# Second attention: the order in which the sync engine issues stores and loads of the relative terms

### What does this kernel compute?

```python
def _L0_attn_ref(x, Wq, Wk, Wv, Eq, Ek, Ev):      # x: (4, 128, 512), 16 heads of 32
    r = jnp.arange(S)
    rel = jnp.clip(r[:, None] - r[None, :], -MAX_DIST, MAX_DIST) + MAX_DIST
    ...
    q, k, v = (proj(Wq), proj(Wk), proj(Wv))
    a_q = Eq[rel]
    a_k = Ek[rel]
    a_v = Ev[rel]
    content = jnp.einsum('bhld,bhmd->bhlm', q, k)
    rel_k = jnp.einsum('bhld,lmd->bhlm', q, a_k)
    rel_q = jnp.einsum('bhmd,lmd->bhlm', k, a_q)
    pos_pos = jnp.einsum('lmd,lmd->lm', a_q, a_k)
    logits = (content + rel_k + rel_q + pos_pos) * scale
    attn = jax.nn.softmax(logits, axis=-1)
    out = jnp.einsum('bhlm,bhmd->bhld', attn, v) + jnp.einsum('bhlm,lmd->bhld', attn, a_v)
    ...
x = x + _L0_attn_ref(_layernorm(x, axis=-1), ...)
```

### Which lines change?

The stores and loads are the same, each with the same waits; only their order on the sync engine differs. With S for a store and L for a load (kind, group), before: S0 S1 S2 S3 L00 S4 S5 L10 S6 S7 L01 S8 S9 L11 S10 S11 L02 S12 S13 L12 S14 S15 L03 L13. After: S0 S1 S2 L00 S3 S4 L10 S5 S6 L01 S7 S8 L11 S9 S10 L02 S11 S12 L12 S13 S14 S15 L03 L13.

```diff
-            for n in range(4):
-                rel_store(n)
-            for u in range(C):
-                if u == 3:
-                    sp.wait_ge(s["lg_psum"], 1)
-                rel_load(0, u)
-                if u < C - 1:
-                    rel_store(4 * u + 4)
-                    rel_store(4 * u + 5)
-                rel_load(1, u)
-                if u < C - 1:
-                    rel_store(4 * u + 6)
-                    rel_store(4 * u + 7)
+            rel_store(0)
+            rel_store(1)
+            rel_store(2)
+            rel_load(0, 0)
+            rel_store(3)
+            rel_store(4)
+            rel_load(1, 0)
+            rel_store(5)
+            rel_store(6)
+            rel_load(0, 1)
+            rel_store(7)
+            rel_store(8)
+            rel_load(1, 1)
+            rel_store(9)
+            rel_store(10)
+            rel_load(0, 2)
+            rel_store(11)
+            rel_store(12)
+            rel_load(1, 2)
+            rel_store(13)
+            rel_store(14)
+            rel_store(15)
+            sp.wait_ge(s["lg_psum"], 1)
+            rel_load(0, 3)
+            rel_load(1, 3)
             weight_load(4)
             sp.wait_ge(s["lg_psum"], 3)
```

### Where does the old version spend its time?

How to read it: one execution, slowest core, us unless ns; L and a number is a source line. 1 busy time by engine, 2 the same in 40 slices (tenths; PEclk the granted TensorE clock), 3 DMA queues, 4 the chain that set the end, 5 groups by cost and what they waited for, 6 DMA issues and landing times.

```text
span 715.2 us, 17800 instructions
## 1 busy us (share of the span) xinstructions
PE 700.5 (98%) x7769; PEld 560.0 (78%) x7769; DVE 628.7 (88%) x515; ACT 487.2 (68%) x696; POOL 506.8 (71%) x285
## 2 busy tenths in 40 slices
PE   8999999999999999999999999999999999999988
PEld 7787887888888888888888888888667667878776
DVE  6888999999999999999999999999996467977795
ACT  5578768686776867777686777768653446735682
POOL 2663989999999999999999999996894020054400
PEclk9999999999999999999999999999999999999999
DMA  8411010101101010110101011010003799621101
GB/s 329 149 50 38 22 61 2 60 2 60 60 2 60 2 60 1 60 60 2 61 1 61 6 55 60 1 60 1 2 1 119 237 363 372 246 105 60 60 1 60
DMA packets 15934, 53.93 MB, mean 75 GB/s; under 512 B 1905, under 2 KB 2417, under 8 KB 12529
## 3 DMA queue, kind: packets, MB, share of 16 engines
q1 hardware_dynamic: 15856, 52.80, 20.7%
HBM read 42.38 MB, written 10.42 MB: 74 GB/s over the span
## 4 chain that ended last, share of the span: by engine, by line
PE 76%; DVE 15%; ACT 4%; issue 3%; DMA 2%; POOL 0%; SPq 0%; DVEq 0%; POOLq 0%; ACTq 0%
PE ps L478 20%; PE ps L501 19%; PE ps L522 8%; PE ps L545 7%; PE ps L400 3%; DVE extra L1574 3%; DVE extra L1603 2%; DVE s_buf L1596 2%; DVE ps L1603 2%; PE ps L599 2%; PE ps L456 2%; PE ps L411 2%; PE ps L879 2%; PE ps L392 2%; PE ps L748 1%
## 5 line engine op out<-in xcount | busy, mean ns | idle before, releaser
L1417 POOL TENSOR_TENSOR s_buf<-s_buf,r_all 128x1024 f32<-128x1024 f32 x92 | 195.1, 2159 | 2.4 <-DVE r_all L1616 2.4
L1071 ACT COPY s_buf<-ps 128x1024 f32<-128x1024 f32 x128 | 123.2, 1015 | 31.2 <-PE ps L522 31.2
L1087 ACT ACTIVATE s_buf<-s_buf 128x1024 f32<-128x1024 f32 x128 | 133.8, 1063 | 7.8 <-DVE s_buf L1596 7.8
L1574 DVE TENSOR_REDUCE extra<-s_buf 128x128 f32<-128x2048 f32 x48 | 109.3, 2277 | 4.6 <-ACT s_buf L1071 4.6
L1596 DVE TENSOR_TENSOR s_buf<-s_buf,ps 128x2048 f32<-128x2048 f32 x48 | 106.9, 2283 | 0.5
L1384 POOL TENSOR_TENSOR v_buf<-v_buf,extra 128x512 f32<-128x512 f32 x64 | 80.9, 1296 | 7.9 <-ACT v_buf L1063 7.9
L1603 DVE TENSOR_REDUCE ps<-s_buf 128x128 f32<-128x4096 f32 (+1 forms) x16 | 67.6, 4227 | 15.3 <-ACT s_buf L1087 15.3
L1063 ACT COPY v_buf<-ps 128x512 f32<-128x512 f32 x64 | 37.6, 587 | 63.9 <-PE ps L501 63.1
L522 PEld LDWEIGHTS ps<-q_t,k_t 32*128 32x128 f32 x2048 | 63.0, 186 | 18.7 <-issue 17.3
L522 PE MATMUL ps<-q_t,k_t 32*128 32x128 f32 x2048 | 75.1, 283 | 0.2
L1603 DVE TENSOR_REDUCE extra<-s_buf 128x128 f32<-128x2048 f32 x32 | 72.9, 2277 | 0.9 <-ACT s_buf L1087 0.9
(11 more groups left out here) (275 smaller groups left out, 1483.0 us busy)
## 6 DMA issues: line engine op xcount, KB each, us to landing
rel_scratch<-blocks SPq DMA_DIRECT2D x32, 286.0 KB, 7.8
extra<-in_ctxT SPq DMA_DIRECT2D x8, 1024.0 KB, 4.9
s_buf<-rel_scratch SPq DMA_DIRECT2D x7, 1114.0 KB, 9.3
raw<-in_ctxT SPq DMA_DIRECT2D x7, 1024.0 KB, 4.9
s_buf<-in_Wv SPq DMA_DIRECT2D x2, 1024.0 KB, 9.9
raw<-in_Wq SPq DMA_DIRECT2D x2, 1024.0 KB, 7.1
extra<-in_EvRel SPq DMA_DIRECT2D x1, 2048.0 KB, 11.9
extra<-rel_scratch SPq DMA_DIRECT2D x1, 1114.0 KB, 8.5
```

What stands on the lines that cost most here:

```text
L1071: copy(piece(t, 2 * w + u).rearrange("p e (u n) -> p (e u) n", u=2), ps[:, 2 * u:2 * u + 2, :]).then_inc(s["s_evac"], 1)
L1087: nc.scalar.activation(piece(t, p), piece(t, p), ACT.Exp).then_inc(s["exp_done"], 1)
L1417: pool.tensor_tensor(part, part, spread(r_all, 4), ALU.mult).then_inc(s["attn_pool"], 1)
L1574: nc.vector.tensor_reduce(m_ps if k == 0 else m_next[:, k % 2, :], over_pairs(t, 2 * k, 2), AX.XY, ALU.max).then_inc(s["max_done"], 1)
```

### How fast was the old version?

| | |
|---|---|
| median of 3 runs | 715.69 us |
| the runs | 719.79, 715.65, 715.69 us |
| span of the profiled execution | 715.2 us |
| busy in the span | PE 700.5 us, DVE 628.7, ACT 487.2, POOL 506.8 |
| stores to the scratch, one half | 286 KB, 32 of them |
| loads from the scratch | 1114 KB, 8 of them |
| stretch of the change | about 555 to 616 us |

### What happened to the run time?

New time over old: 1.0158, so slower.

The changed kernel takes 728.07 us (median; 727.60 to 729.42), the kernel before 715.97 us in the same comparison. The ratio is 1.0158, with a 95% interval of 1.0136 to 1.0179: slower. The forecast was 716.6 us with a range of 714.4 to 720.2, and a chance of 0.05 for slower by over 1%.

The account below looks back on a forecast made before the run. The prediction took transfers as the limit until the last loads, with no bytes moved away. A gain of at most 0.9 us against a cost of 1 to 3 us left about +0.9 us: 716.6 us, between 714.4 and 720.2.

Parts of the forecast that it names:

- The step that failed: DMA queue: with one store and a half in flight while a load waits, it may run dry some tenths of a us each round.
- The volume argument: Last key load (0, 3): still behind all sixteen stores and the same six loads, so sooner only by about 0.9 us.
- one store and a half: DMA queue: what the prediction took to be left in flight while a load waits for its stores.
- The rival: Load rounds: load plus store plus latency, 7.5 instead of 6.2 us, five rounds, 722 us; slower by over 1% had 0.05.
- at most 0.9 us of gain: Start of the stretch: DMA share 0.85 leaves air, so load (0, 3) can land about 0.9 us sooner.
- The ceiling of the gain: TensorE's wait for the last key load, (0, 3): 0.96 us, all that lies on the path.
- VectorE's wait for the sixth load: Load (1, 2): the 3.64 us wait should shrink, as the load passes one store, 1.6 us; next logits wait for (0, 3) anyway.
- The staging slots: Rounds 14 and 15: stores held behind loads delay first values product and transposes 1 to 1.5 us, mostly hidden by 0.96 us.

### Why was the prediction wrong?

**The main cause.** The changed kernel is 1.58% slower (728.07 against 715.97 us) because the sync engine waits at each load for a store that it issued only after the load before, with one store, 572 KB, left in the queue behind it. Before the change a load and two stores, 2258 KB, stood there. The DMA engines, which had been full, run out of work once a round: the rate falls to between 53 and 150 GB/s every 7 to 8 us, and averages 294 instead of 360 GB/s between 572 and 611 us. The last key load is issued at 611.55 instead of 600.84 us, the last logits begin 9.1 us later, and the span is 10.6 us longer. Three runs take the cause apart, beside the kernel before, which took 717.03 us there. With the changed order of bytes but each of five loads reading and awaiting older stores, the kernel took 716.99 us (ratio 1.0006). With the sooner waits but each load issued behind the next store, as before, it took 719.66 us (1.0046). With the changed order for the first three loads only it took 723.80 us (1.0096). Neither the order nor the sooner wait costs the 1.58%; the awaited store standing behind a load, with only one store behind it, does.

**Where the round's time goes.** One round of the changed kernel, as its trace has it: load (0, 1) is issued at 579.83 us, the second half of the next awaited store at about 581.0, it lands at 587.8, and the next load goes at 587.88: 8.05 us, of which 6.76 from issue to landing. In the kernel before a half store also took 8.0 us to land (the median from 572 to 605 us), but it had been issued ahead of the load before, and that load and two stores stood behind it, so the engines worked through that time and a load went every 6.2 us.

The one store behind the awaited one is 1.6 us of work at 363 GB/s, and it does not bridge the gap. The engines' busy share falls 0.1 us after the landing at 587.82 us and stays at 0.1 to 0.4 until 589.0, 1.1 us after the load's issue; the rate is back above 300 GB/s only at 590.05 us. So nearly all of the store behind had gone through before the landing was known, as far as the rate tells.

The Trainium skill puts a fixed part of about 2.0 us in each transfer beside its bytes, most of it for the confirmation of the write ("DMA: Bandwidth & Descriptors", "Anatomy of one DMA — SWDGE (gpsimd) path", for transfers issued by another engine than here). The trace agrees in kind, with 2.9 us and more beside the bytes: the eight half stores ahead of the first load in the kernel before, with little else in the queue, landed 3.6 to 4.2 us after their issue, while 286 KB are 0.7 us at 400 GB/s, the rate of the fullest slices. In one round load and store together, 1114 + 572 KB, are 4.2 us at that rate, and from the load's issue to the store's landing it is 8.0 us.

**The step that failed.** The prediction granted that the queue "may run dry for some tenths of a us in each round". This term was mis-sized, and nearly all of the slower outcome is that term; the 1.6 us of clock below had no term at all. Loads came every 8.2 us on average (49.2 us for six) instead of 6.2, so it was 2.0 us a round, twelve in six rounds. The volume argument, that load (0, 3) lands when all stores and six loads are through and so cannot move, holds only while the queue is never empty; the change is what empties it. The prediction took what stays in flight for one store and a half; by the order it is one store, and nothing compared it with the load and two stores of before.

**The rival.** The prediction's sentence on how it might be slower had the mechanism: each load waits for a store issued just after the previous load. Its price, 7.5 us a round over five rounds and 722 us, was too low on both counts, since six rounds of 8.2 us came about, and it had a chance of only 0.05.

**The other steps.** The prediction took at most 0.9 us of gain from unused DMA time at the start. The first load does go 1.17 us sooner, but the unused time was not filled: from 558 to 564 us the rate is 254 GB/s, where it was 258. The lead is lost again in the very next round, where the second load comes at 572.44 us instead of 569.77. The ceiling of the gain, TensorE's wait of 0.96 us, was never reached. VectorE's wait for the sixth load, (1, 2), was expected to shrink from 3.64 us and grew to 5.77.

**The staging slots.** The prediction put 1 to 1.5 us on stores that are held behind loads, so that their staging slots come free late. That was also too low. ScalarE waits 4.55 and 3.68 us for slots in rounds 14 and 15, and the third values product ends at 615.2 us instead of 609.1, 6.1 us later. But TensorE then waits 3.94 us more for the load, so the slots are not what sets the end. They are late for the same reason as the loads; with the bytes in the same changed order and older stores awaited, nothing was lost at all. What would remain of the slots' delay with punctual loads was not tried.

**The clock.** Before, TensorE's granted clock is 1.00 throughout the stretch. After, by stretch from 582 us (PE busy is the second figure, the clock the last but two):

```profile
582.00:589.00 7.00, 5.08 (x86) 3.94 (x84) 3.19 (x5) 2.81 (x2) 2.75 (x1) 1.00 0.87 312
589.00:595.00 6.00, 3.85 (x75) 3.22 (x76) 5.93 (x4) 1.11 (x1) 2.00 (x2) 0.78 0.96 319
...
613.00:620.00 7.00, 3.06 (x16) 2.35 (x15) 6.14 (x3) 3.11 (x4) 0.00 (x0) 0.97 0.97 324
620.00:627.00 7.00, 7.00 (x66) 6.17 (x65) 3.04 (x4) 2.44 (x6) 0.00 (x0) 0.78 1.03 431
```

The clock is at its lower level, 1.2 instead of 2.4 GHz, for part of the time, most in two stretches (0.78 on average), each time after TensorE had idled: it is busy 5.08 of 7 us ahead of the first and 3.06 of 7 ahead of the second. There, 16 transposing matmuls take 3.39 and 3.26 us instead of 1.97. The second case stands on the path: with the 32 matmuls behind it, it adds 1.6 us. The Trainium skill says that TensorE's clock is throttled to half by default and that activity lifts this ("TensorE: Matmul & The Clock Gate", "What's actually happening"). The trace agrees, with 0.78 behind the idle time and 1.00 in the stretch after, 627 to 634 us.

**The sum.** 9.1 us of later landing and 1.6 us of clock are 10.7 us, against 10.6 us between the spans. The medians differ by 12.1 us. Every run with a span on record lies 1.7 to 1.9 us above it, so the profiled execution of before took an estimated 717.0 us, 1.0 us above its median of 715.97, and that of after, 727.60 us, lies 0.5 us below its median. 10.6 + 1.0 + 0.5 = 12.1 us: the rest is scatter between executions of one kernel, not a further cost of the change.

### What carries over to other kernels?

When a full transfer queue is fed by one engine that also waits for landings in program order, ask of each wait how many bytes, loads and stores together, are still queued behind the awaited transfer. They have to last until the landing is known (here 1.6 us of work were over 0.1 us behind it) and from there until new bytes move (here 1.1 us).

With 572 KB behind, the engines ran dry in every round (728.07 us). With 1686 KB they still lost a little (719.66 us, 339 GB/s on average instead of 371), and with 2258 KB nothing to see (the kernel before, never below 303 GB/s from 572 to 605 us); 2830 KB gained nothing more (717.66 against 717.03 us). With 1144 KB, at a single load, the rate stayed above 300 GB/s past the landing in the changed kernel and fell to 161 where the loads before it had awaited older stores. These runs differ in more than these bytes, so the figures bracket the need and do not fix it.

A load that can be issued sooner is worth nothing if the next wait is then for a store behind it, and a claim of the kind "the volume is fixed, so the landing is fixed" needs that the queue stays full.

### What did the runs show of the hardware?

In the changed kernel the DMA rate falls from about 400 to between 53 and 150 GB/s in the two slices of 0.98 us from a load's issue on, and needs about five slices more to be back near 400. Around one load, the engines' busy share was 0.1 to 0.4 for 1.1 us from its issue on, and then 0.5 to 0.9 at only 164 to 268 GB/s for another microsecond, so a busy share alone hides part of the loss. The awaited half stores, issued behind one load and another half store, landed 5.7 to 7.3 us later; the half stores ahead of the first load, with little else in the queue, took 3.6 to 4.2 us. I had counted on a loss of tenths of a microsecond. What is lost early is not recovered later in a stretch that the DMA engines limit: the order changed in three loads of six cost 0.96%, in all six 1.58%.
